# Time mixing with one difference per step, exponents in three buffers, and its sums on the matmul engine

### Which function is being tuned?

```python
k = h @ Wk
v = h @ Wv
sr = jax.nn.sigmoid(h @ Wr)
...
def step(carry, kv):
    p, q, o = carry
    kt, vt = kv
    no = jnp.maximum(o, u + kt)
    A = jnp.exp(o - no)
    E = jnp.exp(u + kt - no)
    y = (A * p + E * vt) / (A * q + E)
    no2 = jnp.maximum(w + o, kt)
    A2 = jnp.exp(w + o - no2)
    E2 = jnp.exp(kt - no2)
    return ((A2 * p + E2 * vt, A2 * q + E2, no2), y)
init = (zeros, zeros, full(-1e+38))
...
y = _wkv(spatial_decay / Tlen, spatial_first / Tlen, k, v)
x = x + sr * y @ Wo
```

### What does the change do?

Of the reference's four exponents only one difference is formed now: `gap`, w + (maximum before the step) - k. Relu of -gap, gap, c - gap and gap - c, with c = w + u, then one exponential with scale -1 over four rows, give the decay, entry, keep and boost factors; these stand in three buffers. ScalarE takes exp(-r) of a chunk ahead of its exponents. k, v are read by VectorE from PSUM. GpSimd makes the two products with the old states, VectorE the two with v, and TensorE adds numerator and denominator by four matmuls with the identity. The reciprocal is exp(-ln(.)) on ScalarE, with a table that holds both. The loops are unrolled, and the stages of a chunk lie in successive turns: VectorE's turn c does gaps(c), states(c-1), gate(c-2), mix(c-3), add(c-4). The lines that went are those of the functions shown above; "..." stands for them.

```diff
@@ -1424,18 +1424,33 @@
             ps = lambda n, s: ctx.enter_context(nc.psum_tensor(f"{name}_{n}", s, F32))
             sem = lambda n: nc.alloc_semaphore(f"{name}_{n}")
             ctile, part = load(ctx, name, RWKV)
...
+            top, p, q = (sb(n, [128, 2 * STRIP + 1]) for n in ("top", "p", "q"))
+            gap, ev = sb("gap", [128, STRIP]), sb("ev", [128, STRIP])
+            fade = sb("fade", [128, 3, 4, STRIP])
+            er = sb("er", [128, 3, STRIP])
+            past, now_v, under, gated_t, mixed = (sb(n, [128, 2, STRIP]) for n in ("past", "now_v", "under", "gated", "mixed"))
+            w_t, u_t, c_t, n_t = (sb(n, [128, 1]) for n in ("w_t", "u_t", "c_t", "n_t"))
+            KP, RP, DP, OP = (ps(n, [128, 512]) for n in ("KP", "RP", "DP", "OP"))
+            VP, NP = ps("VP", [128, 2, 512]), ps("NP", [128, 2, 512])
+            (loaded, set_up, k_made, v_made, r_made, edged, topped, gapped, relued, exped, er_out, valued, q_scanned,
+             p_scanned, bonus_made, weighted, num_made, den_made, gated, logged, inverted, ready, out_made, added) = (
+                sem(n) for n in ("loaded", "set_up", "k_made", "v_made", "r_made", "edged", "topped", "gapped", "relued",
+                                 "exped", "er_out", "valued", "q_scanned", "p_scanned", "bonus_made", "weighted", "num_made",
+                                 "den_made", "gated", "logged", "inverted", "ready", "out_made", "added"))
             block = ctx.enter_context(nc.Block())
+            DECAY, ENTER, KEEP, BOOST = range(4)
+
+            def cols(c):
+                return slice(c * STRIP, (c + 1) * STRIP)
+
+            def before(c):
+                return slice(c % 2 * STRIP, c % 2 * STRIP + STRIP)
+
+            def behind(c):
+                return slice(c % 2 * STRIP + 1, c % 2 * STRIP + STRIP + 1)
+
+            def first(c):
+                return slice(c % 2 * STRIP, c % 2 * STRIP + 1)
 
             @block.sync
             def _(sp):
@@ -1445,149 +1460,180 @@
             def _(pe):
                 pe.wait_ge(loaded, 16)
 
...
+                def inward(c):
+
+                    toks = z[:, cols(c)]
+                    if c:
+                        pe.wait_ge(gapped, c)
+                    pe.matmul(KP[:, 0:STRIP], part("wk"), toks, start=True, stop=True).then_inc(k_made, 1)
+                    if c:
+                        pe.wait_ge(er_out, c)
+                    pe.matmul(RP[:, 0:STRIP], part("wr"), toks, start=True, stop=True).then_inc(r_made, 1)
+                    if c >= 2:
+                        pe.wait_ge(bonus_made, c - 1)
+                    pe.matmul(VP[:, c % 2, 0:STRIP], part("wv"), toks, start=True, stop=True).then_inc(v_made, 1)
+
+                def total(c):
+                    pe.wait_ge(weighted, 2 * c + 2)
+                    pe.wait_ge(bonus_made, c + 1)
+                    if c >= 2:
+                        pe.wait_ge(ready, c - 1)
+                    pe.matmul(NP[:, c % 2, 0:STRIP], base("ident"), past[:, c % 2, :], start=True, stop=False)
+                    pe.matmul(NP[:, c % 2, 0:STRIP], base("ident"), now_v[:, c % 2, :], start=False, stop=True).then_inc(num_made, 1)
+                    if c:
+                        pe.wait_ge(gated, c)
+                    pe.matmul(DP[:, 0:STRIP], base("ident"), under[:, c % 2, :], start=True, stop=False)
+                    pe.matmul(DP[:, 0:STRIP], base("ident"), fade[:, c % 3, BOOST, :], start=False, stop=True).then_inc(den_made, 1)
+
+                def outward(c):
+                    pe.wait_ge(ready, c + 1)
+                    if c:
+                        pe.wait_ge(added, c)
+                    pe.matmul(OP[:, 0:STRIP], part("wo"), mixed[:, c % 2, :], start=True, stop=True).then_inc(out_made, 1)
+
+                inward(0)
+                for c in range(CHUNKS + 3):
+                    if c + 1 < CHUNKS:
+                        inward(c + 1)
+                    if 0 <= c - 1 < CHUNKS:
+                        total(c - 1)
+                    if c >= 3:
+                        outward(c - 3)
 
             @block.scalar
             def _(act):
...
+                act.preload_act_table_set("natural_log_exp_and_others")
+                act.wait_ge(set_up, 4)
+
+                def fades(c):
+
+                    act.wait_ge(gapped, c + 1)
+                    if c >= 3:
+                        act.wait_ge(den_made, c - 2)
+                    act.activation(fade[:, c % 3, DECAY, :], gap[:, :], ACT.Relu, scale=-1.0).then_inc(relued, 1)
+                    act.activation(fade[:, c % 3, ENTER, :], gap[:, :], ACT.Relu).then_inc(relued, 1)
+                    act.activation(fade[:, c % 3, KEEP, :], gap[:, :], ACT.Relu, bias=c_t[:, :], scale=-1.0).then_inc(relued, 1)
+                    act.activation(fade[:, c % 3, BOOST, :], gap[:, :], ACT.Relu, bias=n_t[:, :]).then_inc(relued, 1)
+                    act.wait_ge(relued, 4 * (c + 1))
+                    act.activation(fade[:, c % 3, :, :], fade[:, c % 3, :, :], ACT.Exp, scale=-1.0).then_inc(exped, 1)
+
+                def receptance(c):
+                    act.wait_ge(r_made, c + 1)
+                    if c >= 3:
+                        act.wait_ge(gated, c - 2)
+                    act.activation(er[:, c % 3, :], RP[:, 0:STRIP], ACT.Exp, scale=-1.0).then_inc(er_out, 1)
+
+                def inverse(c):
+                    act.wait_ge(gated, c + 1)
+                    act.activation(gated_t[:, c % 2, :], gated_t[:, c % 2, :], ACT.Ln).then_inc(logged, 1)
+                    act.wait_ge(logged, c + 1)
+                    act.activation(gated_t[:, c % 2, :], gated_t[:, c % 2, :], ACT.Exp, scale=-1.0).then_inc(inverted, 1)
+
+                for c in range(CHUNKS + 2):
+                    if c < CHUNKS:
+                        receptance(c)
+                        fades(c)
+                    if c >= 2:
+                        inverse(c - 2)
 
             @block.gpsimd
             def _(pool):
...
+                for c in range(CHUNKS):
+                    pool.wait_ge(q_scanned, c + 1)
+                    pool.wait_ge(p_scanned, c + 1)
+                    if c >= 2:
+                        pool.wait_ge(num_made, c - 1)
+                        pool.wait_ge(den_made, c - 1)
+                    pool.tensor_tensor(under[:, c % 2, :], fade[:, c % 3, KEEP, :], q[:, before(c)], ALU.mult).then_inc(weighted, 1)
+                    pool.tensor_tensor(past[:, c % 2, :], fade[:, c % 3, KEEP, :], p[:, before(c)], ALU.mult).then_inc(weighted, 1)
 
             @block.vector
             def _(dve):
                 dve.wait_ge(loaded, 16)
...
                 dve.tensor_scalar(w_t[:, :], part("decay"), 1.0 / TOK, None, ALU.mult).then_inc(set_up, 1)
                 dve.tensor_scalar(u_t[:, :], part("first"), 1.0 / TOK, None, ALU.mult).then_inc(set_up, 1)
                 dve.wait_ge(set_up, 2)
...
+                dve.tensor_tensor(c_t[:, :], w_t[:, :], u_t[:, :], ALU.add).then_inc(set_up, 1)
+                dve.wait_ge(set_up, 3)
+                dve.tensor_scalar(n_t[:, :], c_t[:, :], -1.0, None, ALU.mult).then_inc(set_up, 1)
+
+                def edge(c, row, value):
+
+                    if c % STRIPS == 0:
+                        return dve.memset(row[:, 0:1], value)
+                    return dve.tensor_copy(row[:, 0:1], row[:, 2 * STRIP:2 * STRIP + 1])
+
+                def edges(c, lag):
+
+                    return 3 * (c // 2) + lag
+
+                def gaps(c):
+                    if c:
+                        dve.wait_ge(topped, c)
+                    if c % 2 == 0:
+                        edge(c, top, -1e38).then_inc(edged, 1)
+                        dve.wait_ge(edged, edges(c, 1))
+                    dve.wait_ge(k_made, c + 1)
+                    dve.tensor_tensor_scan(top[:, behind(c)], w_t[:, :].broadcast_to([128, STRIP]), KP[:, 0:STRIP],
+                                           top[:, first(c)], ALU.add, ALU.max).then_inc(topped, 1)
+                    dve.wait_ge(topped, c + 1)
+                    if c:
+                        dve.wait_ge(relued, 4 * c)
+                    dve.scalar_tensor_tensor(out=gap[:, :], in0=top[:, before(c)], scalar=w_t[:, :], in1=KP[:, 0:STRIP],
+                                             op0=ALU.add, op1=ALU.subtract).then_inc(gapped, 1)
+
+                def states(c):
+                    if c:
+                        dve.wait_ge(q_scanned, c)
+                        dve.wait_ge(p_scanned, c)
+                    if c >= 2:
+                        dve.wait_ge(weighted, 2 * (c if c % 2 == 0 else c - 1))
+                    if c % 2 == 0:
+                        edge(c, q, 0.0).then_inc(edged, 1)
+                        edge(c, p, 0.0).then_inc(edged, 1)
+                    dve.wait_ge(exped, c + 1)
+                    dve.wait_ge(v_made, c + 1)
+                    dve.tensor_tensor(ev[:, :], fade[:, c % 3, ENTER, :], VP[:, c % 2, 0:STRIP], ALU.mult).then_inc(valued, 1)
```

(73 more changed lines are left out.)

### What does the profiler show before the change?

One profiled execution on the slowest core, in us unless ns is written; L12 is line 12 of the kernel. 1 busy time (PEld: TensorE's weight loads), 2 busy tenths in 40 slices (PEclk: granted clock), 3 DMA queues, 4 the chain that ended last, 5 costly groups with the idle time before them and its releaser, 6 DMA issues. The chain is left out here.

```text
span 5475.2 us, 137115 instructions
## 1 busy us (share of the span) xinstructions
PE 4754.3 (87%) x52928; PEld 2402.7 (44%) x52928; DVE 3685.5 (67%) x6313; ACT 2712.5 (50%) x4340; POOL 1068.2 (20%) x948
## 2 busy tenths in 40 slices
PE   8899898999888999999999998779999993224987
PEld 3677634777333444444444443334444431111333
DVE  7788637888445555555555552568888878888653
ACT  6566676666662333333333334434444472223565
POOL 0566412666110000000000000000000003332720
PEclk9999999999989999999999999879999996656999
DMA  0000000000000000000000000000000000000001
GB/s 15 6 4 4 3 2 9 4 4 4 2 2 1 1 1 1 1 1 1 1 1 1 1 1 1 2 16 0 0 0 0 0 0 2 0 0 0 2 17 47
DMA packets 2749, 22.45 MB, mean 4 GB/s; under 512 B 258, under 2 KB 1282, under 8 KB 1794
## 3 DMA queue, kind: packets, MB, share of 16 engines
q1 hardware_dynamic: 2306, 15.81, 0.8%
HBM read 9.39 MB, written 6.42 MB: 3 GB/s over the span
## 5 line engine op out<-in xcount | busy, mean ns | idle before, releaser
L998 DVE TENSOR_REDUCE att_stat<-att_P 128x1 f32<-128x448 f32 (+1 forms) x1400 | 808.2, 619 | 668.1 <-PE att_P L813 667.9
L919 ACT ACTIVATE att_probs<-att_S 128x896 f32<-128x896 f32 (+1 forms) x700 | 641.7, 917 | 1115.2 <-PE att_S L838 1115.2
L813 PE MATMUL att_P<-Y,att_zr 64*64 64x448 f32 x5488 | 695.8, 544 | 26.4 <-DVE att_stat L998 26.4
L851 PE MATMUL att_U<-att_probs,att_xt 64*64 64x448 f32 x5488 | 706.4, 537 | 0.3 <-ACT att_probs L919 0.3
L838 PE MATMUL att_S<-att_zq,Y 64*64 64x448 f32 x5488 | 691.3, 543 | 10.8 <-ACT att_probs L919 9.9
L492 POOL TENSOR_TENSOR wa_scores<-wa_scores,wa_stat 128x784 f32<-128x784 f32 x256 | 384.7, 1503 | 379.6 <-DVE wa_stat L580 379.6
L1286 PE MATMUL moe_H<-moe_ys,c_moe 64*128 64x392 f32 x2048 | 423.1, 504 | 0.0
L1295 PE MATMUL moe_O<-moe_g,c_moe 128*64 128x392 f32 x2048 | 393.3, 505 | 0.0
L813 PEld LDWEIGHTS att_P<-Y,att_zr 64*64 64x64 f32 x5488 | 243.2, 134 | 321.8 <-issue 288.4
L851 PEld LDWEIGHTS att_U<-att_probs,att_xt 64*64 64x64 f32 x5488 | 251.7, 133 | 282.5 <-issue 259.2
L1460 PE MATMUL mix_OP<-mix_mixed,c_mix 128*128 128x392 f32 x64 | 53.5, 940 | 361.9 <-DVEq L1570 361.9
(11 more groups left out here) (300 smaller groups left out, 7819.7 us busy)
## 6 DMA issues: line engine op xcount, KB each, us to landing
out<-X SPq DMA_DIRECT2D x1, 6272.0 KB, 16.2
c_rt<-in_routed SPq DMA_DIRECT2D x1, 2290.0 KB
c_moe<-in_moe SPq DMA_DIRECT2D x1, 2060.0 KB
Y<-in_patches SPq DMA_DIRECT2D x1, 1568.0 KB, 7.1
wa_kexp<-in_masks SPq DMA_DIRECT2D x1, 588.0 KB, 4.9
c_wa<-in_swin SPq DMA_DIRECT2D x2, 230.5 KB
c_base<-in_base SPq DMA_DIRECT2D x1, 456.0 KB, 3.2
wa_bias<-in_rpb SPq DMA_DIRECT2D x2, 196.0 KB
```

The costliest lines, as they stand in the source:

```text
L813: mm = pe.matmul(rate_bank(n, s)[c:c + C], zr[half(s), j % 2, m * 128 + c:m * 128 + c + C], y[half(s), j * TOK + kg * QB:j * TOK + (kg + 1 ...
L851: mm = pe.matmul(U[half(s), c // C, 0:QB], xt[c:c + C, j % 2, kt, half(s)], probs[c:c + C, k % 3, s, :], start=(kt == 0), stop=(kt == KEY_ ...
L919: act.activation(probs[0:w, k % 3, :, :], S[0:w, :, 0:QB], ACT.Exp).then_inc(exped, 1)
L998: dve.tensor_reduce(stat[0:w, i % 2, s, kg:kg + 1], rate_bank(n, s)[0:w], AX, ALU.max).then_inc(maxed, 1)
```

### How fast was the old version?

| | before |
|---|---|
| time, median of 3 (lowest to highest) | 5479.31 us (5479.12 to 5481.78) |
| profiled execution, its own time / span of its profile | 5477.01 us / 5475.2 us |
| busy TensorE / VectorE / ScalarE / GpSimd, whole span | 87% / 67% / 50% / 20% |
| first and last start of a matmul with Wo (the time mixing) | 4548.3 / 5026.4 us |
| granted TensorE clock, 4700 to 4850 us | 0.61 |

### What was predicted before the run?

VectorE was taken to bound the time mixing: 32 chunks at 8.0 us (256 us) plus about 20 us to fill and drain make 276 us, against about 490 us before. That is 214 us less: 5265 us, range 5230 to 5330 us.

### Faster or slower?

New time over old: 0.9443, so faster.

| | before | after |
|---|---|---|
| time, median of 4 (lowest to highest) | 5479.62 us (5479.12 to 5481.78) | 5176.3 us (5171.72 to 5176.76) |
| profiled execution: span | 5475.2 us | 5174.5 us |
| time mixing, first k matmul to end of last add | 4525.7 to 5028.0: 502.3 us | 4526.6 to 4728.1: 201.5 us |

The ratio is 0.9443, 95% interval 0.9429 to 0.9457: 303 us less. The spans differ by 300.7 us, and the time mixing alone by 300.8 us, so the gain lies in this phase.

The account below looks back on a forecast made before the run.

Parts of the forecast that it names:

- The direction: Whole kernel: faster by over 0.2%, chance 0.95; within 0.2%, 0.02; slower by over 0.2%, 0.03.
- VectorE as the bound: Time mixing: VectorE, busy for 134 of 150 us before, still bounds after the change.
- ScalarE and TensorE fit within VectorE's turn: Time mixing, per chunk: ScalarE some 5.2 us, TensorE's eight matmuls about 6 us at a faster clock, VectorE 8.0 us.
- The wide exponential: ScalarE, per chunk: one exponential four times as wide, estimated at 1.5 us.
- 8.0 us a chunk: Time mixing after the change: VectorE's operations, slowing by GpSimd and waits together; 32 chunks make 256 us.
- 6.5 us of operations: VectorE, per chunk: three scans at 1.03 us and six elementwise operations at 0.57 us stay.
- 1 us for the slowing by GpSimd: VectorE, per chunk: added because an operation beside GpSimd's two products can take 1.2 instead of 0.57 us.
- 0.5 us for waits: VectorE, per chunk: 0.5 us added for its waits.
- 20 us to fill and drain: Time mixing: about 20 us to fill and drain, added to 256 us for 32 chunks, making 276 us.
- an old stage of 490 us: Time mixing before the change: taken as about 490 us, against 276 us forecast after it.
- the forecast gain of the stage: Time mixing: 276 us where it was about 490 us, so 214 us less.
- The rival that was named: Time mixing: clock stays low, GpSimd's 2.6 us in series with TensorE's 13.4 us, near 5515 us; slower by over 0.2%: 0.03.

### Why was the prediction wrong?

**Main cause of the measured outcome.** VectorE sets the pace of the time mixing before and after, and a chunk's share of the stage fell from 502.3/32 = 15.7 us to 201.5/32 = 6.3 us, because VectorE has less to do, is no longer slowed by GpSimd, and hardly ever waits in the steady part (1.3 us of 140). Of these 9.4 us,

- 2.6 us were the slowing by GpSimd: with GpSimd's operations of the old kernel cut to one column the old stage shrank by 83 us, all of it busy time of VectorE. With the new kernel's PSUM operands moved to SBUF, 1.1 us a chunk came back; that the rest went because GpSimd has two products a chunk instead of four operations fits this, but no run shows it alone;
- 2.7 us were the reciprocal: with it put back on VectorE in the new kernel the stage grew by 87 us;
- about 2.6 us were other operations, by the rows: six elementwise operations of 0.56 to 0.58 us and most of the edge copies went, two products of 0.54 and 0.55 us came;
- the rest, about 1.5 us by subtraction, were waits and gaps between operations: VectorE's idle time in the stage fell from 55 to 11 us, 1.4 us a chunk. The old trace names 17.8 us of waits for the output matmul and 16.2 us that VectorE's own sequencer ended; whether the unrolled loops or the new order took the latter away is not shown.

The first two are shown by runs that changed just that; the last two are sums of rows. All of it hangs on the staggered turns: with the same operations, but a chunk's stages in one turn, the kernel took 5600.35 us in a single run, 118 us more than before the change.

**What was right.** The direction, VectorE as the bound, and that ScalarE and TensorE fit within VectorE's turn: they were busy for 112.9 and 130.4 of 140 us. TensorE's clock rose from a mean of 0.61 to 1.00, the 2.4 GHz level, with TensorE busy for 93% of the time instead of 29%. The wide exponential was forecast at 1.5 us and took 1.51 us. The old stage was read rightly too: VectorE was busy for 446.9 of its 502.3 us, so its waits were short.

**What failed: the size of a chunk after the change.** The forecast was 8.0 us a chunk, made of 6.5 us of operations, 1 us for the slowing by GpSimd and 0.5 us for waits. Measured were 5.87 us between chunks. What failed most is the price for GpSimd beside VectorE; two smaller terms of the chunk were too large as well. The steps, each in its size:

- *"beside which a VectorE operation can take 1.2 instead of 0.57 us: I add 1 us for that"*. It cost nothing: the four operations beside GpSimd's products took 0.54 to 0.56 us. The 1.2 us (a mean of 1197 ns for the old product with q) were read from operations with both operands in SBUF; the new ones take one operand from PSUM, as the diff shows. With that operand put into SBUF in four operations, the gate and the last product slowed to 0.87 and 0.92 us and the time rose by 37 us. The Trainium skill states this in "SBUF — State Buffer", section "Who interferes with whom": a VectorE instruction with two SBUF inputs contends with a GpSimd instruction that reads SBUF, one with at most one SBUF input, outside the two-port modes, does not. The traces here agree, with 0.56 us against up to 1.38 us.
- *"0.5 us for waits"*. There were hardly any; VectorE was busy for 138.7 of 140 us.
- *6.5 us of operations*. The durations sum to 6.6 us with the edge copies, but they pass in 5.87 us, since an operation that waits for nothing starts some 0.09 us before the end of the one ahead of it. In the old kernel much was chained, each operation waiting for the one ahead of it; in the new order, edge copies apart, only `gap` needs the operation right ahead of it, and it starts 0.03 us after the end of that one.
- *20 us to fill and drain* (the first and last turns, in which only some stages run), *and an old stage of 490 us*. They were 201.5 - 32 x 5.87 = 13.7 us, and 502.3 us.

In sum: 32 x 2.13 = 68 us from the chunk, 6 us from the fill and 12 us from the old stage make the 87 us between the forecast gain of the stage (214 us) and the measured one (301 us).

**The rival that was named.** Slower, at about 5515 us, if TensorE's clock stays low and GpSimd and TensorE stand in series. (Its own terms, 32 chunks of 16 us and 20 us of fill against 490 us, give 5521 us.) Much of that happened when the turns were put back into one: the mean clock was 0.65, VectorE waited 6.9 us a chunk for the sums and 6.2 us for ScalarE and the output matmul, and the time was 5600 us. It did not happen in the change, where the sums of a chunk have a turn of their own.

### What carries over to other kernels?

Before adding a price for GpSimd beside VectorE, look at where the operands lie: an operation that reads one of its two inputs from PSUM kept its lone time here, one that reads both from SBUF took up to 0.8 us longer beside a GpSimd operation. Where several engines hand a piece of work around, count the hand-overs as well as the operations: the same operations gave a time mixing of 201.5 us with each stage in a turn of its own and of 620.7 us with all in one. And when neighbours on VectorE do not wait for each other, sum the steps between their starts, not their durations.

### What did the runs show of the hardware?

- When VectorE and GpSimd collide, either may pay. With both operands of VectorE's operations in SBUF, in one turn GpSimd's product took 2.63 us beside VectorE operations of 0.56 us, in the next GpSimd took 1.20 us and VectorE 1.38 us.
- TensorE's clock fell when each chunk held a wait. With the reciprocal back on VectorE, TensorE was idle for 2.70 us in the chunk looked at, and the float32 matmuls behind that wait took 0.90, 1.16 and 1.51 us, where one takes 0.82 us at the 2.4 GHz level; the mean granted clock was 0.90 at 8.6 us a chunk. With all stages in one turn it was 0.65 at 19.3 us a chunk.
- A logarithm and an exponential on ScalarE took 0.52 and 0.53 us for 392 columns, VectorE's reciprocal 2.60 us.
